# Delta rule: the output norm's epsilon scaled by the query's squared norm, instead of the output's sum scaled by the query's norm

### Which function is being tuned?

```python
HV, HK, DK, DV, EPS = 16, 8, 64, 64, 1e-06
def _l2norm(x):
    return x * jax.lax.rsqrt(jnp.sum(x * x, -1, keepdims=True) + EPS)
...
q = _l2norm(q) * DK ** (-0.5)
k = _l2norm(k)
...
def step(S, xs):
    q_t, k_t, v_t, g_t, b_t = xs
    S = S * jnp.exp(g_t)[..., None, None]
    kv = jnp.einsum('bhk,bhkv->bhv', k_t, S)
    S = S + jnp.einsum('bhk,bhv->bhkv', k_t, (v_t - kv) * b_t[..., None])
    o_t = jnp.einsum('bhk,bhkv->bhv', q_t, S)
    return (S, o_t)
...
var = jnp.mean(o * o, axis=-1, keepdims=True)
o = o * jax.lax.rsqrt(var + EPS) * norm_w * jax.nn.silu(z)
return o.reshape(b_, t_, V_DIM) @ W_out
```

### Which lines change?

The sums of squares are no longer multiplied by the squared reciprocal of the query's root. Instead epsilon times DK times the squared root of the query (`eq`) is added to them, the root is taken without a bias, and the reciprocal is used as it is, without the second product. `eq` is made once per pair, by a copy out of PSUM and one scale-and-square; the reciprocal there is taken of the keys' half alone.

```diff
-        rkq = s.sb("rkq", [P, 3, 2, 2, HK])
-        rq2 = s.sb("rq2", [P, 2, HK])
+        rkq = s.sb("rkq", [P, 3, 2, HK])
+        eq = s.sb("eq", [P, 3, 2, HK])
...
                 def total(k):
                     dve.wait_ge(s["a_osq"], half(k, 1))
                     n2 = nrm[:, k % 2, :].rearrange("p (k v) -> p k v", v=2)
-                    rq = rkq[:, k // 2 % 3, k % 2, 1, :]
-                    link(V.tensor_tensor(rq2[:, k % 2, :], rq, rq, ALU.mult))
-                    V.tensor_tensor(n2, n2, bcast(rq2[:, k % 2, :], 2, 2), ALU.mult).then_inc(s["v_ss"], 1)
+                    dve.wait_ge(s["v_eq"], k // 2 + 1)
+                    V.tensor_tensor(n2, n2, bcast(eq[:, k // 2 % 3, k % 2, :], 2, 2), ALU.add).then_inc(s["v_ss"], 1)
 
                 def inverse_norm(k):
                     dve.wait_ge(s["a_or"], k + 1)
-                    n2 = nrm[:, k % 2, :].rearrange("p (k v) -> p k v", v=2)
-                    link(V.reciprocal(nrm[:, k % 2, :], nrm[:, k % 2, :]))
-                    V.tensor_tensor(n2, n2, bcast(rkq[:, k // 2 % 3, k % 2, 1, :], 2, 2), ALU.mult)\
-                        .then_inc(s["v_rn"], 1)
+                    V.reciprocal(nrm[:, k % 2, :], nrm[:, k % 2, :]).then_inc(s["v_rn"], 1)
 
                 def inverse_norms(m):
                     dve.wait_ge(s["p_nt"], m + 1)
-                    V.reciprocal(rkq[:, m % 3, :, :, :].rearrange("p e w k -> p (e w k)"), BKK[:, 256:256 + 4 * HK])\
-                        .then_inc(s["v_rk"], 1)
+                    n4 = BKK[:, 256:256 + 4 * HK].rearrange("p (e w k) -> p e w k", e=2, w=2)
+                    q2 = eq[:, m % 3, :, :]
+                    link(V.tensor_copy(q2, n4[:, :, 1, :]))
+                    V.reciprocal(rkq[:, m % 3, :, :], n4[:, :, 0, :]).then_inc(s["v_rk"], 1)
+                    V.scalar_tensor_tensor(q2, q2, EPS1 * DK, q2, ALU.mult, ALU.mult).then_inc(s["v_eq"], 1)
 
                 def norms(m):
                     dve.wait_ge(s["v_rk"], m + 1)
-                    rk = bcast(rkq[:, m % 3, :, 0, :], 3, 2)
+                    rk = bcast(rkq[:, m % 3, :, :], 3, 2)
...
                 def root_out(k):
                     act.wait_ge(s["v_ss"], k + 1)
-                    A_(nrm[:, k % 2, :], nrm[:, k % 2, :], ACT.Sqrt, bias=w["eps"][:, 0:1], scale=1.0 / DK)\
+                    A_(nrm[:, k % 2, :], nrm[:, k % 2, :], ACT.Sqrt, scale=1.0 / DK)\
                         .then_inc(s["a_or"], 1)
```

More of the change, by code:

```diff
@@ L1775, in delta1 @@
                     "v_ks", "a_qs", "v_s", "v_o", "v_lt", "v_at", "v_ac", "v_tt", "v_conv", "v_by", "v_ss",
-                    "v_rn", "v_rk", "p_nm", "p_nt", "a_rt", "v_link", "g_x", "g_s", "g_d1", "g_t", "g_t0", "g_halo", "g_on", "g_hw", "g_ac", "v_nm", "a_kq", "g_ud",
+                    "v_rn", "v_eq", "v_rk", "p_nm", "p_nt", "a_rt", "v_link", "g_x", "g_s", "g_d1", "g_t", "g_t0", "g_halo", "g_on", "g_hw", "g_ac", "v_nm", "a_kq", "g_ud",
                     "a_m", "a_w", "a_on", "a_sq", "a_osq", "a_or", "d_al0", "d_al1", "d_out",
```

### What did one profiled run look like?

The page is one execution under the profiler, slowest core; times in us unless marked ns, Lnnn a source line. Parts: engine busy times, 40 slices in busy tenths (PEclk is TensorE's granted clock), DMA queues, the critical chain, the costliest instruction groups (busy, mean ns, idle before and its releaser), DMA issues. The chain is left out here.

```text
span 2600.5 us, 64388 instructions
## 1 busy us (share of the span) xinstructions
PE 2082.3 (80%) x25432; PEld 1293.0 (50%) x25432; DVE 1836.7 (71%) x4473; ACT 1476.2 (57%) x4029; POOL 790.5 (30%) x852
## 2 busy tenths in 40 slices
PE   2698988998988674578888988898898884777984
PEld 1244444444444363245555656565565563455652
DVE  2377777777776533789989999889989963673433
ACT  0266677676676421546777777777767664222221
POOL 1000101001001134124444444444445442104884
PEclk9599999999998887689989999989989986698997
DMA  5100000000000052010000000000000003334334
GB/s 178 50 1 1 8 6 5 9 5 9 5 5 9 9 150 86 17 33 12 14 8 12 17 14 13 13 13 13 13 13 5 5 4 104 81 99 101 45 44 89
DMA packets 109533, 85.58 MB, mean 33 GB/s; under 512 B 22366, under 2 KB 97282, under 8 KB 108976
## 3 DMA queue, kind: packets, MB, share of 16 engines
q1 hardware_dynamic: 95664, 68.31, 9.0%
q0 software_dynamic: 13568, 13.14, 3.1%
HBM read 59.22 MB, written 22.71 MB: 32 GB/s over the span
## 5 line engine op out<-in xcount | busy, mean ns | idle before, releaser
L624 ACT ACTIVATE Pr<-Pr,nmax 128x512 f32<-128x512 f32 x512 | 341.3, 715 | 173.2 <-DVE nmax L555 170.5
L729 PE MATMUL bank<-ident,Pr 128*128 128x128 f32 x2048 | 302.4, 290 | 82.2 <-DVE PT L564 65.3
L729 PEld LDWEIGHTS bank<-ident,Pr 128*128 128x128 f32 x2048 | 232.8, 147 | 254.6 <-DVE PT L564 165.4
L555 DVE CUSTOM_DVE_ANT_0 Pr<-bank,Tb 128x512 f32<-128x512 f32 x512 | 330.7, 683 | 22.9 <-PE bank L715 22.9
L564 DVE COPY PT<-bank 128x512 f32<-128x512 f32 x256 | 176.4, 689 | 176.4 <-PE bank L743 171.8
L2095 DVE TENSOR_TENSOR pr<-AC,Tc 128x30 f32<-128x30 f32 (+14 forms) x480 | 232.5, 484 | 35.3 <-POOL Tc L1968 21.4
L2491 PE MATMUL bank<-Wcv,hw 128*128 128x512 f32 x512 | 241.0, 614 | 4.0 <-ACT bank L2282 2.8
L2096 DVE TENSOR_TENSOR Tc<-Tc,pr 128x30 f32<-128x30 f32 (+14 forms) x480 | 184.2, 384 | 16.5
L631 ACT ACTIVATE PT<-bank 128x512 f32<-128x512 f32 x256 | 150.8, 589 | 71.7 <-PE bank L743 66.9
L715 PE MATMUL bank<-kp,qp 8*128 8x512 f32 x1024 | 172.5, 663 | 0.8 <-DVE nmax L555 0.8
L1917 POOL TENSOR_TENSOR Xs<-vt,Xs 128x512 f32<-128x512 f32 x64 | 80.6, 1278 | 248.4 <-DVE Xs L2010 248.1
(11 more groups left out here) (407 smaller groups left out, 4411.7 us busy)
## 6 DMA issues: line engine op xcount, KB each, us to landing
aB<-alpha SPq DMA_DIRECT2D x64, 128.0 KB, 2.8
Tb<-scores SPq DMA_DIRECT2D x1, 7168.0 KB
w<-in_L_ffn_W SPq DMA_DIRECT2D x16, 256.0 KB, 5.7
rawW<-in_L_ffn_up_w SPq DMA_DIRECT2D x16, 256.0 KB, 3.1
rawW<-in_L_ffn_gw SPq DMA_DIRECT2D x16, 256.0 KB, 3.5
rawW<-in_L_ffn_down_w SPq DMA_DIRECT2D x16, 256.0 KB, 4.2
disp<-zero SPq DMA_DIRECT2D x1, 2580.0 KB, 15.0
xin<-disp SPq DMA_DIRECT2D x8, 322.5 KB, 6.3
```

The lines of the kernel that those rows point to most:

```text
L555: V.tensor_tensor_reduce(out=Pr[:, s, i, :], in0=pS[hh][:, :], in1=Tb[:, h, at:at + L], scale=-1.0, scalar=3.0e38, op0=ALU.add, op1=ALU.mi ...
L624: A_(Pr[:, s, i, :], Pr[:, s, i, :], ACT.Exp, scale=-1.0, bias=nmax[:, s, i:i + 1])\
L729: last = TR(pT[m % 2][:, t * P:(t + 1) * P], Pr[:, (G % 2) * HG + hh, t, j * P:(j + 1) * P], ident[:, :])
```

### How long did it take before?

| | us |
|---|---|
| median of 3 runs | 2611.93 |
| lowest, highest | 2600.95, 2617.08 |
| profiled execution, its time | 2602.31 |
| profiled execution, its span | 2600.5 |
| TensorE / VectorE / ScalarE / GpSimd busy in the span | 2082.3 / 1836.7 / 1476.2 / 790.5 |
| VectorE's product into `nrm` (L2019), first and last start | 1190.1, 2165.2 |

### What was predicted before the run?

VectorE's queue, nearly full in the delta rule's loop, was taken to bound the kernel: 13.1 saved - 6.6 added + 1.1 = 7.6 us, plus 2 of holds, so 2611.9 - 9.6 = 2602.3 us; range 2588 to 2614.

### What happened to the run time?

Change in run time: -0.75%.

The changed kernel takes 2590.55 us (median of 11 runs, 2588.57 to 2604.80), beside 2611.93 us for the kernel before in the same rounds. The ratio, taken over all of these executions, is 0.9925, with a 95% interval from 0.9906 to 0.9944. That is 19.6 us less (14.6 to 24.6); the two medians alone are 21.4 us apart. The forecast was 2602 us, 9.6 us less, with a range of 2588 to 2614: the direction and "within 1%" held, the range held with less than 3 us to spare at its lower end, and the likeliest size was about half of what came.

What follows compares the result with a forecast made beforehand.

Steps and rivals of the forecast that it cites:

- within 1%: Whole kernel: the time stays within 1% of the kernel before, chance 0.87; faster by over 1% 0.10, slower 0.03.
- what bounds the loop: Delta rule's loop: VectorE, 92.31 of 100 us busy, sets the end; 64 instructions taken out save 13.1 us.
- a hold is passed on, not saved: VectorE's removed products, booked at 30.7 us: the next instruction is held by the same GpSimd product, so only 13.1 us is sure.
- the price of the added pair: Copy and scale-and-square, once per pair of steps: 6.6 us added, 1.1 us back from the halved reciprocal.
- the holds, given 2 us: Removed products on VectorE: of some 20 us of holding by GpSimd, 2 us may go too.
- The rival that didn't come: Added copy and square held by GpSimd, about 1.2 us each: 38 us less 13 saved, some overlapping waits; 2625 us.

### Why was the prediction right in its direction and half in its size?

**The main cause.** The time fell because VectorE, 92% busy in the delta rule's loop, has two small instructions fewer in each of 32 steps. With both products put back into the changed kernel it took 2614.75 us, ratio 1.0017 (0.9999 to 1.0036) to the kernel before, so nothing else in the change is needed for the gain of 19.6 us. The product behind the reciprocal seems to be the larger part: put back alone it cost 16.5 us (9 to 24), the squared product alone 7.8 us (0 to 16). In the changed code an added pair of instructions per two steps takes a small part back.

**Right: what bounds the loop.** The prediction took VectorE's queue as what sets the end and priced the 64 instructions at 0.165 us and 0.04 us of gap each, 13.1 us. From start to start, 0.20 and 0.21 us a step are what the timelines show. A product with nobody waiting for it, put behind the reciprocal in the changed kernel, cost 14.1 us (8 to 20), so most of the time goes by VectorE's queue itself.

**Right: a hold is passed on, not saved.** The squared product was booked at 20.9 us, mean 652 ns against 164 at the median, since GpSimd's products held it. With it gone the addition that comes next is booked at 20.7 us, mean 648 ns; one of them lasts 1.35 us and ends 0.03 us behind a GpSimd product of 1.91 us that had begun before it. Put back alone, it is booked at 20.5 us again and costs 7.8 us (0 to 16), not 20. Whoever had counted the booked time would have been some 13 us out on this line.

**Wrong by a little: the price of the added pair.** The added copy and scale-and-square were put at 6.6 us, less 1.1 us for the smaller reciprocal, 5.5 us net, and at some 0.4 us of delay a pair for the state's read-out. Durations of such short instructions overlap the next start; from the first of the group to the read-out it was 0.25 us and is 0.38, so 0.13 us a pair and about 2 us net. That is 3.4 of the 10 us missing.

**Wrong: the holds, given 2 us.** This term is what the forecast lacked most: 19.6 us less the 11.0 by starts leaves 8.6, where it had 2, with no reason given for the 2. The prediction saw holds as time that is handed from one instruction to the next, and left them nearly as they were. But they also depend on when each queue arrives. Put back alone, a product with a plain length of 6.7 us cost 16.5; the same product with nobody waiting for it cost 14.1 (8 to 20); a reciprocal of 9.2 us in its place, never held itself, cost 15.7 (9.5 to 22). So the extra is not the product's own hold, and not mainly the chain through ScalarE. What is left is that VectorE's later work shifts against GpSimd's; that is argued and seen at one place, and not shown for the whole of it. The place: at the top of a pair of steps VectorE's small product either slips in between two products of GpSimd (0.18 us, the next copy 1.25) or misses the gap (1.31 and 1.93), 1.81 us apart. Of the last 14 pairs, 5 take the long form in the changed kernel, 10 with the product back, 12 with the one nobody waits for, 10 with the reciprocal. The count does not give the times by itself, as the kernel before shows: two profiles of it have 6 and 2 such pairs, and the one with 2 took 23.6 us more than the changed kernel.

**The rival that didn't come.** That the added copy and square would be held by GpSimd for 1.2 us each, for 2625 us in all. (The held copy that it was priced by took 1.93 us, not 1.2.) They are booked at 135 and 110 ns. At that point GpSimd is idle, waiting for the read-out that follows them (7.49 us of idle in the timeline).

**No luck in the direction.** Both wrong terms erred to the same side, so nothing cancelled: the direction rests on the 13.1 us, which the starts confirm. The measured time lies inside the range by less than 3 us, at its lower end, as the range was drawn around a saving of half the size.

**What stays open.** The table sets each kernel's mean pair of steps apart, over the 13 pairs from the start of the third to the start of the sixteenth. Plain length is each VectorE instruction at the shortest that its shape and tiles show in any of the eight profiles; held is what it took beyond that; idle is waiting with a named releaser. Durations overlap the next start, so the three don't add up to the pair. Each row is one profiled execution, whose own time stands beside the kernel's median.

| | profiled, us | median, us | mean pair, us | held | idle | long form, of 14 | ratio |
|---|---|---|---|---|---|---|---|
| before, first profile | 2602.3 | 2611.9 | 64.58 | 10.55 | 2.46 | 6 | 1 |
| before, second profile | 2612.2 | 2611.9 | 64.65 | 10.12 | 2.90 | 2 | 1.001 |
| changed | 2588.6 | 2590.6 | 63.50 | 10.05 | 2.56 | 5 | 0.9925 |
| product behind the reciprocal back | 2607.9 | 2607.6 | 64.64 | 11.05 | 2.30 | 10 | 0.9988 |
| the same, nobody waiting | 2603.7 | 2601.9 | 64.46 | 11.17 | 2.03 | 12 | 0.9979 |
| second reciprocal | 2605.5 | 2606.0 | 64.43 | 10.69 | 2.34 | 10 | 0.9985 |
| squared product back | 2604.8 | 2597.6 | 64.60 | 10.40 | 3.00 | 8 | 0.9955 |
| both back | 2629.6 | 2614.8 | 65.13 | 11.37 | 2.14 | 10 | 1.0017 |

In these 13 pairs the changed kernel is 14 to 15 us shorter than the two profiles of before, 1.1 us a pair. Of that, plain length and gaps are 0.7 us a pair, 11 to 12 us in 16 pairs, as the starts say. The rest is 0.5 us less held and 0.1 more idle against the first profile, and 0.1 less held and 0.3 less idle against the second: which hold or wait an execution pays it in is not settled. For the kernels with a product or reciprocal behind the root's reciprocal, alone or with the other product, what goes beyond plain length shows as holds; with the squared product back it shows as idle time as well.

The ends of the loop do not follow the pairs. These are the stretches up to the third pair, of the 13 pairs and from there to the first load of the loop's output: the first profile of before, then the changed kernel (length, busy PE, PEld, DVE, ACT, POOL; granted TensorE clock, DMA share and GB/s).

```profile
1105.10:1216.80 111.70, 87.77 (x1452) 55.30 (x1451) 97.04 (x219) 63.23 (x211) 36.43 (x48) 0.86 0.07 21
1216.80:2056.30 839.50, 746.59 (x14942) 501.98 (x14934) 773.38 (x1596) 623.03 (x2331) 390.20 (x423) 0.95 0.05 12
2056.30:2182.50 126.20, 93.64 (x1924) 66.22 (x1924) 71.17 (x124) 79.10 (x319) 48.68 (x43) 0.88 0.02 5
```

```profile
1099.70:1213.20 113.50, 91.27 (x1452) 56.49 (x1451) 96.25 (x221) 63.15 (x211) 37.02 (x49) 0.83 0.08 21
1213.20:2038.60 825.40, 744.48 (x14942) 502.54 (x14934) 759.33 (x1570) 621.23 (x2329) 390.31 (x423) 0.95 0.05 13
2038.60:2170.30 131.70, 98.51 (x1928) 69.94 (x1924) 62.06 (x116) 79.34 (x321) 48.24 (x43) 0.83 0.02 5
```

The last stretch, where VectorE is busy for half the time only, took 5.5 us longer in the changed kernel's profile, at a granted TensorE clock of 0.83 against 0.88, a mean of its two levels of 1.2 and 2.4 GHz. In the second profile of before it was 126.1 us at 0.88, and with a second reciprocal 134.2 us at 0.79. Over the eight profiles this stretch is the longer the lower its granted clock, and in the changed kernel's execution it took part of the gain of the pairs back; which of the two brings the other about is not shown. The stretch ahead of the loop, the same code in all eight profiles, ended between 1099.7 and 1107.1 us, earliest in the changed kernel's, which is how far one profile each can be trusted.

So 11 of the 19.6 us are accounted for by starts. The other 8.6 are shown to come with the two products, since both put back give the whole gain back, and why is open.

### What carries over to other kernels?

Count a small instruction on a full engine by starts, not by its booked duration: what it is booked with while another engine holds it falls to the next one when it goes. Then expect more or less than that sum, since a fifth of a microsecond can decide whether the next products meet the gaps of the other engine; here 6.7 us of plain length was worth 16.5 (9 to 24), and 6.4 us at another place 7.8 (0 to 16). A range should be open on either side of the sum for that. A gain of this kind should be measured again after the next edit, since a small instruction put into that queue may give it back: a reciprocal of 9.2 us took 15.7 (9.5 to 22) of the 19.6.

### What did the runs show of the hardware that was not expected?

The hand-over between GpSimd's products is decided within hundredths of a microsecond. With the product put back, a VectorE copy that is 0.17 us at its shortest began at 1415.90, 0.01 us behind a GpSimd product of 1.91 us, and took 1.93 us. In the changed kernel the same copy began at 1215.67, inside a GpSimd product that ended 1.2 us later, and took 1.25 us; it was over when GpSimd's next product had just begun, at 1216.85.

Not every GpSimd instruction holds: beside four copies of 128 elements on GpSimd, VectorE's two-input products kept their undisturbed 0.25 us.

```profile
1237.56 1.16 POOL L1904 COPY hw<-hTa 128x128 f32<-128x128 f32 x4
```

```profile
1237.73 0.25 DVE L2094 TENSOR_TENSOR pr<-AC,Tc 128x84 f32<-128x84 f32 x1
1238.01 0.25 DVE L2095 TENSOR_TENSOR Tc<-Tc,pr 128x84 f32<-128x84 f32 x1
```

All 78 products that began beside such copies alone in the changed kernel were within 14 ns of the shortest of their shape.

ScalarE's root of 16 elements a partition took 308 ns with a bias tile, before, and 217 ns without one, after; no change of the time could be laid to it (ns min/median/max).

```profile
L2269 ACT ACTIVATE nrm<-nrm,eps x32: 307/308/318, 1196.4 to 2166.3; 128x16 f32<-128x16 f32 x32
```

```profile
L2268 ACT ACTIVATE nrm<-nrm x32: 215/217/226, 1192.9 to 2154.4; 128x16 f32<-128x16 f32 x32
```

The Trainium skill, "ScalarE: Activation LUTs", section "What ACT_TABLE_LOAD costs", gives about 93 ns for each pointer operand of an ACTIVATE; the 91 ns here agree.
